# Four later stages in one run of steps, with per-item store waits and early weight loads

## The diff under test

The four later loops become one list of steps for each engine. Around each seam, the first steps of the new stage stand among the last steps of the old one, in an order that differs by engine. A load waits for the store of its own item, not for all stores. The weights of both layers get buffers side by side, and are loaded two tensors a step from step 6 of the second causal stage, into memory of tiles that only the first causal stage uses; masks and rotary tables are prepared in its steps 20 to 24, and the first item's load is issued in step 25.

```diff
+NWEIGHTS = 18
+WEIGHTS_AT = 6
+PREPARE_AT = 20
...
-        w3 = sb("w3", [P, 3 * INNER])
-        wo = sb("wo", [P, HP, D])
+        w3 = sb("w3", [P, 2, 3 * INNER])
+        wo = sb("wo", [P, 2, HP, D])
...
-        def pipeline(eng, step):
+        def local_pipeline(eng, local, gated, skip=()):
             def on(i):
                 return tuple(0 <= i + s < NB for s in (1, 0, -1, -2))
-            for i in range(-1, NB + 2):
-                step(i, i % 2, on(i))
+            parts = [local(eng, 0), gated(eng, 0), local(eng, 1), gated(eng, 1)]
+            order = [(0, i) for i in range(-1, NB - 1)]
+            for k in range(4):
+                behind = [(k + 1, -1), (k, NB - 1)] if eng is nc.sync else [(k, NB - 1), (k + 1, -1)]
+                behind += [(k, NB)]
+                behind += [(k + 1, 0), (k, NB + 1), (k + 1, 1)] if k % 2 == 0 and eng not in (nc.tensor, nc.scalar) else [(k, NB + 1), (k + 1, 0), (k + 1, 1)]
+                order += [x for x in behind if x[0] < 4] + [(k + 1, i) for i in range(2, NB - 1) if k < 3]
+            for k, i in order:
+                if (k, i) not in skip:
+                    parts[k](i, i % 2, on(i))
...
+            def later_weights(k):
+                if k == 0:
+                    sp.wait_ge(S("k_ps"), 2 * NB)
+                    sp.wait_ge(S("v_ps"), NB)
+                    sp.wait_ge(S("res_out"), NB)
+                for dst, src in weights[2 * k:2 * k + 2]:
+                    sp.dma_start(dst, src).then_inc(S("w_consts"), 16)
+            def first_hidden():
+                sp.wait_ge(S("w_zeros"), 1)
+                sp_window(sp, 0)(-1, 1, (True, False, False, False))
...
+                if (layer, seg) == (1, 3):
+                    if 0 <= i - WEIGHTS_AT < (NWEIGHTS + 1) // 2:
+                        later_weights(i - WEIGHTS_AT)
+                    if i == PREPARE_AT + HP + 1:
+                        first_hidden()
...
 # sp_window, load of an item's hidden state
-                    if seen(na - 1):
-                        sp.wait_ge(S("c_xT"), na - 1)
-                        carry(sp)
+                    if layer == 0:
+                        sp.wait_ge(S("xn_stored"), 16 * (na + 1))
+                        if i + 1 >= 2:
+                            sp.wait_ge(S("c_xT"), na - 1)
+                    else:
+                        sp.wait_ge(S("d_stored"), at("d_stored", 16 * (i + 2)))
+                        if i + 1 < 2:
+                            sp.wait_ge(S("d_hn"), at("d_hn", NB - 1 + i + 1))
+                        else:
+                            sp.wait_ge(S("c_xT"), na - 1)
+                    carry(sp)
...
 # sp_ffn, the same
-                    if seen(na - 1):
+                    sp.wait_ge(S("c_stored"), 16 * (na + 1))
+                    if i + 1 < 2:
+                        sp.wait_ge(S("c_xT"), NB * (layer + 1) - 1 + i + 1)
+                    else:
                         sp.wait_ge(S("d_hn"), at("d_hn", na - 1))
-                        carry(sp)
+                    carry(sp)
...
 # GpSimd
+                elif (layer, seg) == (1, 3):
+                    if i == PREPARE_AT:
+                        pool.wait_ge(S("w_consts"), 16 * NWEIGHTS)
+                        nc.gpsimd.memset(hs[:], 0.0).then_inc(S("w_zeros"), 1)
...
-                        nc.gpsimd.memset(wv[:], 1.0).then_inc(S("w_zeros"), 1)
-                        nc.gpsimd.memset(hs[:], 0.0).then_inc(S("w_zeros"), 1)
+            pool.wait_ge(S("added"), 2 * NB)
+            nc.gpsimd.memset(wv[:, :, :, :, WD:WD + 1], 1.0).then_inc(S("w_zeros"), 1)
+            local_pipeline(pool, pool_window, pool_ffn)
...
 # TensorE: hidden_T, and pe_ffn's core and front
+                if nf == NB:
+                    pe.wait_ge(S("d_added"), at("d_added", NB))
...
+                    if n == base:
+                        pe.wait_ge(S("c_added1"), at("c_added1", NB * (layer + 1)))
...
+                    if nf == base:
+                        pe.wait_ge(S("c_qT1"), NB * (layer + 1))
...
+            pe.wait_ge(S("added"), 2 * NB)
+            pe.wait_ge(S("w_ready"), 1)
+            pe.wait_ge(S("w_zeros"), 2)
+            local_pipeline(pe, pe_window, pe_ffn)
...
 # VectorE, in steps 20 to 24 of the second causal stage
+            def prepare(hp):
+                if hp == 0:
+                    dve.wait_ge(S("w_consts"), 16 * NWEIGHTS)
+                if hp < HP:
+                    v.tensor_copy(wmask_bf[:, 1, hp], wmask_f[:])
+                    v.tensor_copy(wmask_bf[:, 0, hp, 0:WIN], wmask_f[:, WIN:2 * WIN])
+                    v.memset(wmask_bf[:, 0, hp, WIN:2 * WIN], -1e30)
+                else:
+                    for k in range(2):
+                        last = v.tensor_tensor(trig[:, k], trig_c[:], qk_sc[:, k], ALU.mult)
+                    last.then_inc(S("w_ready"), 1)
```

More of the change, by code:

```diff
@@ L151, in build @@
         ctx = ExitStack()
+        qa = sb("qa", [P, DEPTH, NT, H, W])
+        ka = sb("ka", [P, DEPTH, NT, H, W])
+        ffn = sb("ffn", [P, DEPTH, NT, D])
+        xq = sb("xq", [P, DEPTH, NT, D], BF16)
+        xqT = sb("xqT", [P, DEPTH, T], BF16)
+        pl = sb("pl", [P, 2, 2, NT * H, 4])
+        prod = sb("prod", [P, 2, NT * H, NL])
+        lines = sb("lines", [P, NT * H, NL])
+        lines2 = sb("lines2", [P, NT * H, NL])
+        xround = sb("xround", [P, NT, D])
         xt = sb("xt", [P, DEPTH, NT, D])
-        xr = sb("xr", [P, DEPTH, NT, D])
-        res = sb("res", [P, DEPTH, NT, D])
         stats = sb("stats", [P, NT, 6])
@@ L163, in build @@
         xinv = sb("xinv", [P, NT])
-        xround = sb("xround", [P, NT, D])
-        xq = sb("xq", [P, DEPTH, NT, D], BF16)
-        ffn = sb("ffn", [P, DEPTH, NT, D])
         xnT = sb("xnT", [P, DEPTH, T])
-        xqT = sb("xqT", [P, DEPTH, T], BF16)
         latT = sb("latT", [64, DEPTH, T])
[L170 to L175, removed]
         lss = sb("lss", [P, NT * H])
@@ L187, in build @@
         oT = sb("oT", [P, T])
+        xr = sb("xr", [P, DEPTH, NT, D])
+        res = sb("res", [P, DEPTH, NT, D])
         ctx.close()
         ctx = shared
-        w3 = sb("w3", [P, 3 * INNER])
-        wo = sb("wo", [P, HP, D])
+        w3 = sb("w3", [P, 2, 3 * INNER])
+        wo = sb("wo", [P, 2, HP, D])
+        qk_sc = sb("qk_sc", [P, 2, NT, 4, WD])
+        w1 = sb("w1", [P, 2, 2 * HID])
+        w2 = sb("w2", [P, 2, 3, D])
+        b1 = sb("b1", [P, 2, 6])
+        b2 = sb("b2", [P, 2, NT, D])
+        lgb = sb("lgb", [P, 2, 2])
         trig_c = sb("trig_c", [P, NT, 4, WD])
-        trig = sb("trig", [P, NT, 4, WD])
-        qk_sc = sb("qk_sc", [P, NT, 4, WD])
         wmask_f = sb("wmask_f", [P, 2 * WIN])
+        trig = sb("trig", [P, 2, NT, 4, WD])
         wmask_bf = sb("wmask_bf", [P, 2, HP, 2 * WIN], BF16)
@@ L220, in build @@
         woT = sb("woT", [P, NT, HP, P])
[L223 to L227, removed]
         dstats = sb("dstats", [P, NT, 6])
@@ L345, in store @@
                 sp.dma_start(tile_of(x1_d if layer_of(n) == 0 else x2_d, n % NB), res[:, m]).then_inc(S("stored"), 16)
+            weights = [(tile[:, k], ins[f"{name}_{k}"]) for k in range(2) for tile, name in
+                       ((w3, "w3"), (wo, "wo"), (qk_sc, "qk_sc"), (w1, "w1"), (w2, "w2"), (b1, "b1"), (b2, "b2"), (lgb, "lgb"))]
+            weights += [(trig_c[:], ins["trig_c"]), (wmask_f[:], ins["wmask_f"])]
+            assert len(weights) == NWEIGHTS
+            def later_weights(k):
[8 more added lines that the diff above has]
+                sp_window(sp, 0)(-1, 1, (True, False, False, False))
             def step(i, seg, on, late):
@@ L420, in step @@
                 if front:
-                    if seen(nf - 1):
+                    if i >= 2:
                         sp.wait_ge(S("c_added1"), at("c_added1", nf - 1))
+                        carry(sp)
+                    elif layer == 1:
+                        sp.wait_ge(S("d_res"), at("d_res", NB - 1 + i))
                         carry(sp)
@@ L461, in step @@
                 if core:
-                    if seen(n - 1):
+                    if i - 1 < 2:
+                        sp.wait_ge(S("c_added1"), at("c_added1", NB * (layer + 1) - 1 + i - 1))
+                    else:
                         sp.wait_ge(S("d_res"), at("d_res", n - 1))
-                        carry(sp)
+                    carry(sp)
                     if seen(16 * n):
@@ L473, in step @@
                             carry(sp)
+                        sp.wait_ge(S("stored"), 16 * (NB + i))
                         sp.dma_start(x2t[:, 1 - par], natural(x2_d, i - 1)).then_inc(S("d_x2"), 16)
@@ L491, in _ @@
             causal_pipeline(sp, [sp_causal(sp, layer) for layer in range(2)])
[L492 to L515, removed]
+            sp.wait_ge(S("w_zeros"), 2)
+            local_pipeline(sp, sp_window, sp_ffn, skip=[(0, -1)])
             if seen(16 * NB * len([p for p in phases if p[0] == "D"])):
@@ L634, in step @@
                     if layer == 0:
```

(54 more changed lines are left out.)

## The program it belongs to

```python
xn = layernorm(x)
x = x + L0_attn(xn) + L0_ffn(xn)      # causal attention, 16 heads of 8, with a bias from Pluecker lines; int8 matmul
xn = layernorm(x)
x = x + L1_attn(xn) + L1_ffn(xn)      # causal attention, one key/value head; two layers of the following
# L1_ffn, per layer l = 0, 1 (8 heads of 64, window 64, hidden 341):
h = shift_token(x)                    # second half of the channels comes from the token before
q, k, v = split(h @ wqkv[l])
q, k = rotary_xpos(l2norm(q) * qs[l], l2norm(k) * ks[l])
x = x + local_attention(q, k, v) @ wo[l]     # each block of 64 sees itself and the block before
h = layernorm(shift_token(x)) * lg[l] + lb[l]
a, g = split(h @ w1[l] + b1[l])
x = x + (a * gelu(g)) @ w2[l] + b2[l]
```

## Baseline

| | |
|---|---|
| time, median of 3 runs | 2810.96 us (2807.0 to 2818.32) |
| profiled execution, time | 2820.31 us |
| profiled execution, span | 2817.9 us |
| TensorE (PE) matmuls busy | 2587.0 us, 92% |
| PE weight loads busy, beside matmuls | 1780.9 us, 63% |
| VectorE (DVE) busy | 1798.9 us, 64% |
| ScalarE (ACT) busy | 1635.7 us, 58% |
| GpSimd (POOL) busy | 1270.5 us, 45% |
| mean granted TensorE clock | 0.968 |

### Its profile

One profiled execution on the slowest core, in us unless ns is written; L12 is line 12 of the kernel. 1 busy time (PEld: TensorE's weight loads), 2 busy tenths in 40 slices (PEclk: granted clock), 3 DMA queues, 4 the chain that ended last, 5 costly groups with the idle time before them and its releaser, 6 DMA issues. The chain is left out here.

```text
span 2817.9 us, 101483 instructions
## 1 busy us (share of the span) xinstructions
PE 2587.0 (92%) x42498; PEld 1780.9 (63%) x42498; DVE 1798.9 (64%) x3986; ACT 1635.7 (58%) x3364; POOL 1270.5 (45%) x941
## 2 busy tenths in 40 slices
PE   4999999998999999986999999979969999999799
PEld 3566666665556655554666666657846666666587
DVE  4577777763555555524777777747747777777576
ACT  1355555553545555534777787753347777777533
POOL 4444445540000000004777777743357777777444
PEclk9999999997999999977999999989989999999899
DMA  1000000000111111102111111113321111111144
GB/s 33 16 27 27 27 27 25 27 23 24 34 34 34 34 34 34 32 18 59 39 36 39 39 39 38 36 28 87 87 60 36 38 39 39 39 35 39 31 118 111
DMA packets 233940, 114.40 MB, mean 41 GB/s; under 512 B 90768, under 2 KB 223952, under 8 KB 233488
## 3 DMA queue, kind: packets, MB, share of 16 engines
q1 hardware_dynamic: 216080, 99.53, 13.6%
q10 hardware_dynamic: 17408, 8.39, 1.0%
HBM read 60.41 MB, written 29.36 MB: 32 GB/s over the span
## 5 line engine op out<-in xcount | busy, mean ns | idle before, releaser
L1181 ACT ACTIVATE pT<-t_ps 128x1024 f32<-128x1024 f32 (+3 forms) x512 | 360.6, 704 | 525.7 <-PE t_ps L710 525.7
L1437 DVE TENSOR_REDUCE negmax<-nat 128x4 f32<-128x1024 f32 (+3 forms) x512 | 418.6, 823 | 336.8 <-PE nat L703 333.2
L596 POOL TENSOR_TENSOR rot<-rot 128x512 f32<-128x512 f32 x256 | 323.9, 1277 | 335.9 <-DVE rot L1643 328.9
L703 PE MATMUL nat<-kT,qT 32*64 32x256 f32 (+1 forms) x8192 | 427.5, 318 | 0.3 <-issue 0.3
L710 PE MATMUL t_ps<-qT,kT 32*64 32x256 f32 (+1 forms) x8192 | 426.8, 317 | 0.9 <-issue 0.9
L1316 ACT ACTIVATE wprobs<-nat,wbias,q_rn 128x128 f32<-128x128 f32 x1024 | 371.9, 477 | 4.7 <-DVE wbias L1670 4.7
L532 POOL TENSOR_TENSOR rstd<-vare,neg_half 128x2 f32<-128x2 f32 x64 | 45.0, 703 | 616.0 <-DVE vare L1487 616.0
L703 PEld LDWEIGHTS nat<-kT,qT 32*64 32x64 f32 x8192 | 253.7, 136 | 63.2 <-issue 9.9
L710 PEld LDWEIGHTS t_ps<-qT,kT 32*64 32x64 f32 x8192 | 253.4, 135 | 5.9 <-issue 4.7
L1665 DVE TENSOR_REDUCE wnegmax<-nat 128x8 f32<-128x1024 f32 x128 | 155.9, 1218 | 119.2 <-PE nat L982 119.2
L696 PE MATMUL nat<-tri,ident_bf 64*64 64x128 bf16 x2048 | 160.5, 229 | 59.5 <-issue 47.7
(11 more groups left out here) (164 smaller groups left out, 5714.7 us busy)
## 6 DMA issues: line engine op xcount, KB each, us to landing
wv<-wv SPq DMA_DIRECT2D x128, 130.0 KB, 2.3
hx<-h_d SPq DMA_DIRECT2D x96, 128.0 KB, 2.7
x_d<-res SPq DMA_DIRECT2D x64, 128.0 KB, 2.6
h_d<-hy SPq DMA_DIRECT2D x64, 128.0 KB, 1.8
hs<-h_d SPq DMA_DIRECT2D x96, 64.0 KB
xt<-in_x SPq DMA_DIRECT2D x32, 128.0 KB, 2.2
qT<-negmax_T SPq DMA_DIRECT2D x256, 4.0 KB
xr<-in_x SPq DMA_DIRECT2D x32, 128.0 KB, 2.1
```

Of the source, the lines that this page charges most:

```text
L596: tt(rot[:, t, a], rot[:, t, a], rot2[:, t, a], ALU.add).then_inc(S(f"c_rs{t}{a}"), 1)
L703: return mm(query_bank(r)[QC * j:QC * j + QC, keys * k:keys * k + keys], qT[W * r:W * r + W, n % QDEPTH, g, QC * c:QC * c + QC], kT[W * r: ...
L1181: nc.scalar.activation(pT[:, n % 2, p0:p0 + 4 * qs].rearrange("p (r s) -> p r s", r=2), key_ps[:, :, 0:2 * qs], ACT.Exp).then_inc(S("e"), 1)
L1437: v.tensor_reduce(negmax[:, 2 * rp:2 * rp + 2, :, c], query_ps[:, 2 * rp:2 * rp + 2, 0:2 * keys].rearrange("p r (k s) -> p r k s", k=2), a ...
```

## Expected

The prediction took TensorE to set the pace inside stages, leaving only the seams: 13 + 9 + 12 + 9 = 43 us saved, plus 2 us in favour, gave 2766 us, range 2752 to 2782 us.

## Timing with the edit

The edit saved 0.92% of the run time.

| | before | after |
|---|---|---|
| time, median | 2809.79 us (2807.0 to 2818.32, 4 runs) | 2783.49 us (2778.66 to 2786.72, 4 runs) |
| ratio | | 0.9908, 95% interval 0.9882 to 0.9934 |
| profiled execution, time and span | 2820.31, 2817.9 us | 2786.72, 2784.2 us |
| mean granted TensorE clock | 0.968 | 0.979 |

The change is faster by 26.3 us, with an interval of 18.5 to 33.2 us. The forecast time was 2766 us: the measured one lies 17.5 us above it and 1.5 us above the range.

A forecast was written before the change was run, and what follows sets the result against it.

The forecast's parts named there:

- the four seams: Causal to window, window to FFN, FFN to window, last window to FFN: 13 + 9 + 12 + 9 = 43 us saved.
- inside the stages TensorE sets the pace and the change leaves its work as it is: Within every stage: TensorE the limit, its work unchanged, so only what happens between stages counts; no us given.
- The counterweights: Clock gain where idle shrinks against cost of about fifteen added steps in a PE-bound stage; net 2 us in favour.
- extra steps in the second causal stage: Fifteen or so steps of loading and preparing in a PE-bound stage; may cost as much as the clock gain.
- shorter idle stretches: Between stages, granted clock 0.51 in the last gap; less idling may bring up to 2 us more at each.
- The strongest rival: Second causal stage: 4 MB of weights delay row maxima, nine loading and five preparing steps stall, 46 us; slower 0.02.

## Afterwards

### Why the prediction was wrong in its size

- **Main cause of the outcome: right.** The kernel is 26.3 us faster (2809.79 to 2783.49 us) because the holes at the four seams shrank. Cut at the stages' sums, they gave 13.9, 8.9, 12.2 and 9.4 us, 44.4 us together; the forecast had 13, 9, 12 and 9 us, 43 together. With the stages' steps put one after the other again, and the early weights and the loads that wait for their own item's store kept, the stretches from the last sum of a window stage to the first sum of the FFN stage went back from 13 to 21 us and the kernel took 2795.59 us.
- **The step that failed: "inside the stages TensorE sets the pace and the change leaves its work as it is".** TensorE's work was left as it was, but in the two FFN stages it does not set the pace alone. Each item's shifted hidden state (the FFN's input, half of its channels from the token before) is loaded only after the load before it has landed, so while loads last the period of the loop can't be below one load's time from issue to landing. In the first FFN stage that was 4.37 us before, where the median step took 4.37 us as well (the mean between sums was 4.26 us, as the last two steps, without a load, take 3.93 and 2.18 us), and 4.64 us after, both medians. The mean went to 4.48 us in the first FFN stage and from 4.34 to 4.54 us in the second, and over 31 steps each that gave 6.5 and 6.2 us back, 12.7 us for which the forecast's sum had no term.
- **Why the load slowed: where its destination lies.** The weights' double buffers and the new order of tiles moved the shifted hidden state in the on-chip memory (SBUF) from 96 to 32 modulo 512 bytes. Its packets end as early as before (3.87 and 3.86 us from the first issue in the first FFN stage), but the last semaphore update, which reports the landing, follows 0.69 us behind the last packet instead of 0.41. With unused tiles that put the later stages' tiles back at their old offsets the kernel took 2767.69 us, 0.9837 of the kernel before, at FFN steps of 4.20 and 4.31 us. With the window stages' tiles put back alone, among them this load's destination, it took 2758.66 us at 4.16 and 4.29 us; with the FFN stages' own tiles put back alone it took 2772.96 us at 4.32 and 4.47 us. The first of these times lies 1.7 us from the forecast of 2766 us: with the tiles at their old offsets the change gives what the sum had, though so near a hit is luck, as the causal part alone ended up to 17 us apart in the profiles. Neither the order of the steps nor the added store wait is the main cause: with either undone the steps stayed between 4.42 and 4.50 us. Open are 0.12 us a step that the second FFN stage got back without the added store wait, and 0.16 us that the first got back with the FFN stages' own tiles alone. The runs moved the shifted load's destination and that of the plain load of the same item together, so the two are not told apart.
- **Could the old trace have shown it?** In part. TensorE was busy for 99 of 100 us of the first FFN stage, which was read as its being the limit; but in the same 100 us VectorE waited 20.8 us, in 23 of 23 items, for that load. A load that every item waits for is at the limit too: here 0.27 us more from its first issue to its landing cost 0.21 us a step. That its landing depends on the offset of its destination was in no row of the trace before.
- **The counterweights.** The extra steps in the second causal stage were to cost up to as much as shorter idle stretches bring, with 2 us left in favour. The 26 steps between the second and the 28th sum of the second causal stage, which hold them, took 454.9 and 456.2 us in two profiles of the kernel before, and between 455.9 and 460.6 us in six profiles of the changed kernel and its variants, so they cost about 2 us on average and 5 us in the changed kernel's profile. Most of it is one step, where the second layer's largest weights are loaded: 18.6 to 21.0 us instead of 18.1 and 18.4. The strongest rival, weights that stall each of the nine loading steps by more than 4 us, did not come true. What the shorter idle stretches bring does not stand out in the window stages, 595.1 to 601.1 us in all profiles.
- **The range.** 44.4 less 12.7 less about 2 leaves 30 us, inside the measured interval of 18.5 to 33.2 us. The range had no room for one more spread: the causal part, before the first seam, ended between 1262 and 1279 us in eight profiles, in changed and unchanged kernels alike, and by and large later where TensorE's clock had been at its lower level (0.5 of the full clock) for longer, 40 to 85 us. Why it stays there longer in one execution than in another, no run shows. Differences of a few us between the times of two kernels can come from there; the FFN steps can't, as in no profile do the clock records show the lower level between the first and the last sum of an FFN stage.

The page of the Trainium skill titled "DMA: Bandwidth & Descriptors", section "Anatomy of one DMA — SWDGE (gpsimd) path", says of transfers issued by GpSimd that the semaphore update waits until the last byte is confirmed in the target memory. These loads are issued by SyncE, and their traces show the same order: the last update comes 0.41 to 0.74 us (medians) behind the last packet, and this part of a load can change while its packets end at the same time.

### What to carry to other kernels

Closing seams between stages was worth here what the idle rows said (44.4 us for a sum of 43), when loads wait for their own item's store and weights are loaded early. But a change that adds buffers also moves every tile behind them: if a stage's steps slow down although its program is the same, put the tiles back at their old offsets with unused ones before looking for a cause in the order of the steps. And before taking a busy engine for the limit, look whether a load that is waited for in every item runs one behind the other, and count its time from issue to landing as a second limit.

### What the runs showed of the hardware

- The time from a load's last packet to its last semaphore update depended on the destination's place in SBUF: 0.41 to 0.44 us with the tile at 96 modulo 512 bytes (three kernels), 0.68 to 0.74 us at 32 (four kernels), for rows of 256 bytes, medians of 26 or 27 loads in each FFN stage. The plain load of the first FFN stage, with rows of 512 bytes into a tile at the same two offsets, took 0.32 and 0.55 us for it. Whether it is the offset within 128, 256 or 512 bytes or something else about the place that counts, these runs don't tell; both offsets are 32 modulo 64.
- The load of the shifted hidden state has three parts of 256 rows, 127 rows and 128 rows of 256 bytes. Its packets come in two bulks of up to 143 in 0.2 us; between them about 8 to 12 pass in 0.2 us, and behind the second bulk 17 down to 11 for about 0.8 us until the load ends (kernel before, first FFN stage). The Trainium skill's page "DMA: Bandwidth & Descriptors", section "Why a DMA increments its semaphore by 16 and not by 1", says that a transfer of 127 partitions goes to a single engine; thin stretches fit that, but the records don't tell which part a packet belongs to.
- TensorE's clock fell to its lower level (0.5 of the full clock, 1.2 GHz) late in the first causal stage, from 642 to 647 us on, for 3 to 38 us (in one profile for 3 us at 619 us besides), in one of eight profiles not at all, in unchanged kernels too. From 620 to 640 us, at a clock of 1.00, matmuls were busy for 17.3 us in a profile with 34 us of it (the changed kernel) and in the one without (the window tiles put back). Two profiles of the kernel before, with 85 and 45 us at the lower level, ended the causal part 13.2 us apart.
